# Opening of a recurrent-attention kernel on 8 cores: shared opening code, other order of weight loads, last transposes of chunk 1 moved

## Chip, cores and metric

The kernel runs on all 8 cores of one Trainium2 chip. The metric is the device time in microseconds of the slowest core. Each core has TensorE (PE, matmul), VectorE (DVE), ScalarE (ACT), GpSimd (POOL) and SyncE (SP), and 16 DMA engines that all its queues share.

## Reference

```python
xn = layernorm(x)                       # (4, 4096, 1024), over the last axis, eps 1e-5
k, v = xn @ Wk.T, xn @ Wv.T             # all weights 1024 x 1024
r = sigmoid(xn @ Wr.T)
kv = k * v
# along the sequence, per channel:
wkv_t   = state + exp(time_first) * kv_t
state   = exp(-exp(time_decay)) * state + kv_t
s = (r * wkv) @ Wo.T
W = sum_k weights[k] * W_ffn[ids[k]]    # 8 of 32 adapters mixed into one matrix
g = silu(xn @ W.T + mixed_bias)
out = x + s * g
```

## The kernel before, in words

Four sequences lie on four pairs of cores. The even core of a pair (the `Half` named `FIRST`) computes positions 0 to 2559 in five chunks of 512; the odd one (`SECOND`) first runs the recurrence alone over 2560 positions (five warm chunks, only k and v), and then computes the last 1536 in three chunks. `either` branches on the core's number, on every engine: the odd program stands first, the even one is the far arm.

A chunk is four tiles of 128 rows (`TPC` = 4). A tile goes through: SP loads x (512 KB, `load_rows`); DVE takes mean and variance (`stats`); POOL makes scale and shift (`scale_and_shift`, three small instructions); ACT normalizes to bf16 (`normalize`, L519); PE transposes eight blocks into a PSUM bank (`transposes`, L259); ACT, or DVE in chunk 0, copies them to `xnt` (`keep_transposed`, L524).

Then the chunk runs in eight slots, one for each block `eb` of 128 output channels; slot number n = 8 x chunk + eb. A slot is a k product and a v product of eight matmuls each (L265), on chunks that give output an r product too, and in some slots the eight transposes of a coming tile. For chunk 1 these are tiles 4 to 7, in slots 4 to 7, at the end of the slot (`tr_slot`, `tile_at`). Chunk 1 starts with a wait for the copies of all four:

```python
            if c:
                e.wait_ge(a_xnt, TPC * c)
```

ACT copies k out of PSUM, and after the r product makes the sigmoid (L550); then it copies transposed tiles and normalizes the next one, in the order written. DVE multiplies k and v (L436), scans (L443), and multiplies by r into `outr` (L460), then takes the statistics of a tile `lead` slots ahead (two on even, three on odd cores). All waits are on semaphores, and each engine runs its instructions in the order written.

The opening treats chunk 0 apart: products of slots 0 and 1 run in two halves of 256 columns between the transposes of tiles 0 to 3 (the head), and `spin` issues matmuls without use. Then come r of slot 0 and r of slot 1 (even cores), and slot 2.

Weights lie in `w_kvr`, one block per `eb`: k, v, r. POOL loads them as f32 and the DMA writes them as bf16. On even cores a load holds all three (768 KB written), on odd ones k and v (512 KB), and r comes later in two loads at slots 26 and 30 (`wr_at`). POOL issues load 0 when x tile 0 has landed, then scales tile 0, load 1, tile 1, load 2, tiles 2 and 3, loads 3 to 7. x tiles 4 to 8 are issued by SP when given weight loads have landed (`x_after`: even 2, 3, 4, 5, 6; odd 0, 1, 2, 3, 5). From slot 7 on POOL loads the adapters' weights (`load_mix`), which PE mixes into `pm` from slot 12 (13) on.

Of the kernel before, what the change touches and what calls it, by code (L numbers as in the profile page):

```python
# [9 lines left out]
BF16 = mybir.dt.bfloat16  # L10
# [5 lines left out]
P = 128  # L16
D = 1024
# [86 lines left out]
def first_rest():  # L104
# [3 lines left out]
    for i in range(len(full) - N_END):  # L108
# [5 lines left out]
             [(m, ob) for m in range(3) for ob in range(NB)], first_rest())  # L114
SECOND = Half(5, 3, 3, 2, [0, 1, 2, 3, 5],
              [13, 17, 21, 25, 29, 33, 37, 40, 43, 46, 49, 51, 54, 57, 60, 62],
              [26, 30], [50, 56],
              [], [("f", m, ob) for m in range(3) for ob in range(NB)][:-N_END])


def build_program():
# [122 lines left out]
    def tensor_program(e, half):  # L244
# [5 lines left out]

        def transposes(t, bank, upper):
            e.wait_ge(a_norm, t + 1)
            if t > TPC:
                e.wait_ge(a_xnt, t - TPC)
            elif t == TPC - 1:
                e.wait_ge(v_xnt, 1)
            for db in range(NB):
                to = bank if db < NB // 2 else upper
                tr = e.transpose(to[:, db * P:(db + 1) * P],  # L259
                                 xn[t % 2][:, db * P:(db + 1) * P], s_ident[:])  # L260
            tr.then_inc(t_tr, 1)
# [46 lines left out]
        for c in range(half.n_chunk):  # L308
            m = c - half.n_warm
            rows = xnt[half.xnt_slot(c)]  # L310
            if c:
                e.wait_ge(a_xnt, TPC * c)
            for eb in range(NB):
                n = NB * c + eb
                if n >= 2:
                    if c == 0:
                        e.wait_ge(q_w[eb], 16)
                    e.wait_ge(a_k, n - 1)
                    product(pk[n % 2], w_kvr, eb * W_EB, rows).then_inc(t_k, 1)
                    e.wait_ge(v_kv, n - 1)  # L320
                    product(pv[n % 2], w_kvr, eb * W_EB + D, rows).then_inc(t_v, 1)
                if m >= 0:
                    if half.wr_at and m == 0 and eb % 4 == 0:
                        e.wait_ge(q_wr[eb // 4], 16)
                    if NB * m + eb >= 2:
                        e.wait_ge(a_r, NB * m + eb - 1)
                    product(pr[n % 2], w_kvr, eb * W_EB + 2 * D, rows).then_inc(t_r, 1)
                t = tile_at(n, half.tiles())
                if t is not None:
                    transposes(t, pt, pt)  # L330
                if n in half.mix_at:
                    mix(half.mix_at[n])
# [181 lines left out]
    def scalar_program(e, half):  # L514
# [23 lines left out]
        for c in range(half.n_chunk):  # L538
            m = c - half.n_warm
            for eb in range(NB):  # L540
                n = NB * c + eb
                e.wait_ge(t_k, n + 1)
                if n >= 2:
                    e.wait_ge(v_kv, n - 1)
                e.copy(k_sb[n % 2][:], pk[n % 2][:]).then_inc(a_k, 1)  # L545
                if m >= 0:
                    e.wait_ge(t_r, NB * m + eb + 1)
                    if NB * m + eb >= 2:
                        e.wait_ge(v_outr, NB * m + eb - 1)
# [33 lines left out]
    def load_rows(e, t, at):  # L583
        e.dma_start(out=row_buf[at], in_=d_x[t * P:(t + 1) * P, :]).then_inc(q_x[at], 16)  # L584

    def sync_program(e, half):
        def load_xt(gi):
            kind, m, ob = half.rest[gi]
            done = (q_xt[half.xt_at(gi)] if gi < half.n_rest
                    else q_xt_end[gi - half.n_rest])  # L590
            e.dma_start(out=xt_sb[half.xt_at(gi)],
                        in_=d_xt[ob * P:(ob + 1) * P, half.cols(m):half.cols(m) + CH]
                        ).then_inc(done, 16)

        for t in range(1, half.tiles()):
            before = half.rows_before(t)
            if t < TPC:
                pass
            elif before is None:
                e.wait_ge(q_w[half.x_after[t - TPC]], 16)  # L600
            else:
                e.wait_ge(a_norm, max(before, t - LOOKAHEAD) + 1)
                e.wait_ge(q_x[half.rows_at(t)], 16 * half.rows_use(before))
            load_rows(e, t, half.rows_at(t))
        e.wait_ge(a_norm, half.tiles())
        for gi in range(6):
            load_xt(gi)
        for gi, (kind, m, ob) in enumerate(half.rest[:half.n_rest]):
            stored = q_out[gi % 4] if gi + 4 < half.n_rest else q_pre[gi + 4 - half.n_rest]
            e.wait_ge(v_y, gi + 1)  # L610
            e.dma_start(out=d_yt[ob * P:(ob + 1) * P, half.cols(m):half.cols(m) + CH],
                        in_=out_sb[gi % 4]).then_inc(stored, 16)
            if gi + 6 < len(half.rest):
                load_xt(gi + 6)

    def sync_ending(e):
# [15 lines left out]
        for i in range(2):  # L632
            e.wait_ge(q_last[i], 16)

    def gpsimd_program(e, half):
        def scale_and_shift(t):
            e.wait_ge(v_mv, t + 1)
            if t >= 2:
                e.wait_ge(a_norm, t - 1)
                e.wait_ge(g_nmr, t - 1)  # L640
            e.tensor_scalar(out=s_vep[t % 2][:], in0=s_mv[t % 2][:, 1:2], scalar1=EPS,  # L641
                            scalar2=1.0, op0=ALU.add, op1=ALU.mult).then_inc(g_vep, 1)
            e.wait_ge(g_vep, t + 1)
            e.tensor_tensor(out=s_rstd[t % 2][:], in0=s_vep[t % 2][:], in1=s_half[:],  # L644
                            op=ALU.pow).then_inc(g_rstd, 1)
            e.wait_ge(g_rstd, t + 1)
            e.tensor_scalar(out=s_nmr[t % 2][:], in0=s_mv[t % 2][:, 0:1],  # L647
                            scalar1=s_rstd[t % 2][:], scalar2=-1.0,
                            op0=ALU.mult, op1=ALU.mult).then_inc(g_nmr, 1)
# [7 lines left out]
        n_cols = 2 * D if half.wr_at else W_EB  # L657

        def load_w(eb):
            e.dma_start(out=w_kvr[:, eb * W_EB: eb * W_EB + n_cols],  # L660
                        in_=d_w[eb, :, 0:n_cols]).then_inc(q_w[eb], 16)

        e.memset(s_half[:], -0.5).then_inc(g_half, 1)
        e.wait_ge(g_half, 1)
        e.wait_ge(q_x[0], 16)
        load_w(0)
        scale_and_shift(0)
        load_w(1)
        scale_and_shift(1)
        load_w(2)  # L670
        scale_and_shift(2)
        scale_and_shift(3)
        for eb in range(3, NB):
            load_w(eb)
        e.wait_ge(t_warm, 1)
        for n in range(NB * half.n_chunk + len(half.ahead)):
            t = tile_at(n + half.lead, half.tiles())
            if t is not None:
                scale_and_shift(t)
            if n in MIX_BEGIN:  # L680
                e.wait_ge(t_v, n + 1)
                load_mix(MIX_BEGIN.index(n))
            if n in half.wr_at:
                h = half.wr_at[n]
                e.dma_start(
                    out=w_kvr[:].rearrange("p (b c) -> p b c", c=W_EB)
                    [:, 4 * h:4 * h + 4, 2 * D:W_EB],
                    in_=d_w[4 * h:4 * h + 4, :, 2 * D:W_EB].rearrange("b p c -> p b c")
                ).then_inc(q_wr[h], 16)
# [101 lines left out]
```

## Time and profile before

| what | value |
|---|---|
| median of 3 runs | 399.27 us (398.89 to 399.67) |
| the profiled execution's own time | 398.44 us |
| its longest span (core 4, even; core 1, odd) | 396.8 us; 396.7 us |
| shortest span of the 8 cores | 394.3 us |
| PE busy | 377.7 us (95%) |
| DVE, ACT, POOL busy | 254.8, 146.3, 65.7 us |

A span runs from a core's first instruction to its last. The time of an execution is 1.6 us above its longest span here. Times in the rows below are us from the start of the core's own span.

### The profile page before, as it was taken

The page shows a single profiled execution, that of the slowest core. Times are in us where ns is not written, and L with a number is a line of the kernel's source. Part 1 is how long each engine was busy: PE and PEld are TensorE (multiplying, and loading weights), DVE is VectorE, ACT ScalarE, POOL GpSimd, SP SyncE. Part 2 cuts the span into 40 slices and gives each one's busy share as a digit, 9 for nine tenths or more (in the row PEclk, how much of TensorE's full clock was granted, in tenths as well). Part 3 has the DMA queues.
Part 4 walks back from the last instruction along what each step waited for, and adds up shares of the span by engine and source line. Part 5 has one row for each costly group of instructions (what it writes and reads, how often), then busy time and mean ns, then how long its engine had stood idle before and what let it go on. Part 6 is the DMA issues. An engine that isn't in the chain of part 4 may idle for free.

```text
span 396.7 us, 6621 instructions; the slowest of 8 cores (394.3 to 396.8 us)
## 1 busy us (share of the span) xinstructions
PE 377.7 (95%) x2035; PEld 178.3 (45%) x2035; DVE 254.8 (64%) x428; ACT 146.3 (37%) x195; POOL 65.7 (17%) x129
## 2 busy tenths in 40 slices
PE   4399989999999999999999999999999999999995
PEld 1174544444454454444444444444444444444442
DVE  3449887876877777677777877666666633344443
ACT  2223754445445445535344444432222322222111
POOL 2422332132123123122122121110000000000000
PEclk9689999999999999999999999999999999999999
DMA  6999838763663899749247508987500154544522
GB/s 188 207 218 197 209 106 177 193 134 95 153 155 105 172 210 239 177 96 212 66 90 138 93 2 159 179 206 149 107 1 2 53 160 145 152 141 155 150 83 85
DMA packets 16795, 55.14 MB, mean 139 GB/s; under 512 B 2032, under 2 KB 2288, under 8 KB 14448
## 3 DMA queue, kind: packets, MB, share of 16 engines
q0 software_dynamic: 4800, 25.17, 36.1%
q1 hardware_dynamic: 11664, 29.37, 22.9%
q8 instruction: 19, 0.31, 0.3%
q14 instruction: 24, 0.20, 0.2%
q10 hardware_dynamic: 288, 0.10, 0.1%
HBM read 73.50 MB, written 6.29 MB: 201 GB/s over the span
## 4 chain that ended last, share of the span: by engine, by line
PE 93%; DMA 3%; SPq 1%; DVE 1%; issue 0%; ACT 0%; DVEq 0%; ACTq 0%
PE pv L265 38%; PE pk L265 29%; PE pk L356 10%; PE pr L265 10%; PE pt L259 3%; DMA outr<-x 3%; PE pm L278 2%; SPq L698 1%; DVE s_st L384 0%; SPq L584 0%; PE pr L259 0%; ACT xnt L524 0%; DVE y_sb L504 0%; ACT k_sb L573 0%; DVE xnt L397 0%
## 5 line engine op out<-in xcount | busy, mean ns | idle before, releaser
L265 PE MATMUL pk<-xnt,w_kvr 128*128 128x512 bf16 (+1 forms) x528 | 122.4, 375 | 6.2 <-DVE xnt L397 4.8
L265 PE MATMUL pv<-xnt,w_kvr 128*128 128x512 bf16 (+1 forms) x528 | 122.2, 375 | 0.0
L443 DVE TENSOR_TENSOR_SCAN y_sb<-s_dec,carry,kv_sb 128x512 f32<-128x512 f32 x64 | 82.2, 1285 | 5.5 <-DVE kv_sb L436 0.5
L265 PEld LDWEIGHTS pv<-xnt,w_kvr 128*128 128x128 bf16 x528 | 52.0, 99 | 59.2
L265 PEld LDWEIGHTS pk<-xnt,w_kvr 128*128 128x128 bf16 x528 | 49.5, 99 | 63.0 <-issue 13.6
L436 DVE TENSOR_TENSOR kv_sb<-k_sb,pv 128x512 f32<-128x512 f32 x64 | 44.0, 687 | 49.3 <-PE pv L265 47.9
L545 ACT COPY k_sb<-pk 128x512 f32<-128x512 f32 x64 | 37.5, 586 | 59.4 <-PE pk L265 59.4
L265 PE MATMUL pr<-xnt,w_kvr 128*128 128x512 bf16 x192 | 45.4, 379 | 0.0
L356 PE MATMUL pk<-xnt,w_m 128*128 128x512 bf16 x192 | 45.4, 379 | 0.0
L265 PE MATMUL pv<-outr,w_o 128*128 128x512 bf16 (+1 forms) x192 | 44.5, 375 | 0.0
L573 ACT ACTIVATE k_sb<-pk,s_bias 128x512 f32<-128x512 f32 x24 | 16.5, 687 | 62.4 <-PE pk L356 62.4
L524 ACT COPY xnt<-pt 128x1024 bf16<-128x1024 bf16 x28 | 28.3, 1010 | 30.1 <-PE pt L259 30.1
L550 ACT ACTIVATE r_sb<-pr 128x512 bf16<-128x512 f32 x24 | 14.3, 597 | 65.8 <-PE pr L265 65.8
L641 POOL TENSOR_SCALAR s_vep<-s_mv 128x1 f32<-128x1 f32 x32 | 5.9, 186 | 169.2 <-DVE s_mv L390 164.1
L384 DVE BATCH_NORM_STATS2 s_st<-outr 128x6 f32<-128x512 f32 x40 | 25.7, 684 | 6.5 <-DMA outr<-x 6.2
L519 ACT ACTIVATE xn<-outr,s_nmr,s_rstd 128x1024 bf16<-128x1024 f32 x20 | 24.8, 1239 | 11.7 <-POOL s_nmr L647 11.7
L265 PEld LDWEIGHTS pr<-xnt,w_kvr 128*128 128x128 bf16 x192 | 18.8, 98 | 22.6
L356 PEld LDWEIGHTS pk<-xnt,w_m 128*128 128x128 bf16 x192 | 18.8, 98 | 22.7
L265 PEld LDWEIGHTS pv<-outr,w_o 128*128 128x128 bf16 x192 | 18.8, 98 | 22.0
L647 POOL TENSOR_SCALAR s_nmr<-s_mv,s_rstd 128x1 f32<-128x1 f32 x32 | 25.6, 801 | 5.6 <-POOL s_rstd L644 5.6
L259 PEld LDWEIGHTS pt<-s_ident,xn 128*128 128x128 bf16 x236 | 15.6, 98 | 8.2 <-issue 1.6
L460 DVE TENSOR_TENSOR outr<-kv_sb,r_sb 128x512 bf16<-128x512 f32 x24 | 16.6, 692 | 4.1 <-DVE kv_sb L454 4.1
(55 smaller groups left out, 197.3 us busy)
## 6 DMA issues: line engine op xcount, KB each, us to landing
wst<-wsel POOLq DMA_DIRECT2D x16, 1024.0 KB, 9.5
outr<-x SPq DMA_DIRECT2D x20, 512.0 KB, 5.3
xbuf<-x SPq DMA_DIRECT2D x12, 512.0 KB, 8.5
xbuf<-xt SPq DMA_DIRECT2D x24, 256.0 KB, 3.0
w_kvr<-w POOLq DMA_DIRECT2D x8, 512.0 KB, 11.7
yt<-kv_sb SPq DMA_DIRECT2D x12, 256.0 KB, 2.1
yt<-y_sb SPq DMA_DIRECT2D x11, 256.0 KB, 2.1
w_kvr<-w POOLq DMA_DIRECT2D x2, 1024.0 KB, 17.4
```

The source lines that it names most:

```text
L259: tr = e.transpose(to[:, db * P:(db + 1) * P], xn[t % 2][:, db * P:(db + 1) * P], s_ident[:])
L265: mm = e.matmul(bank[:, lo:hi], weights[:, base + db * P: base + (db + 1) * P], moving[:, db * CH + lo: db * CH + hi], start=(db == 0), st ...
L356: mm = e.matmul(pk[gi % 2][:], w_m[:, db * D + ob * P: db * D + (ob + 1) * P], xnt[m][:, db * CH:(db + 1) * CH], start=(db == 0), stop=(db ...
L384: e.bn_stats(s_st[t % 2][:, 6 * h:6 * (h + 1)], row_buf[half.rows_at(t)][:, h * CH:(h + 1) * CH]).then_inc(v_stat, 1)
L436: e.tensor_tensor(out=kv_sb[n % 2][:], in0=k_sb[n % 2][:], in1=pv[n % 2][:], op=ALU.mult).then_inc(v_kv, 1)
L443: e.tensor_tensor_scan(out=y_sb[n % 2][:, 1:1 + CH], data0=s_dec[:, eb:eb + 1].broadcast_to((P, CH)), data1=kv_sb[n % 2][:], initial=carry ...
L460: e.tensor_tensor(out=outr[m][:, eb * CH:(eb + 1) * CH], in0=kv_sb[n % 2][:], in1=r_sb[n % 2][:], op=ALU.mult).then_inc(v_outr, 1)
L519: e.activation(xn[t % 2][:], row_buf[half.rows_at(t)], AF.Identity, bias=s_nmr[t % 2][:], scale=s_rstd[t % 2][:]).then_inc(a_norm, 1)
L524: e.copy(transposed(half, t), pt[:].rearrange("p (d t) -> p d t", t=P)).then_inc(a_xnt, 1)
L545: e.copy(k_sb[n % 2][:], pk[n % 2][:]).then_inc(a_k, 1)
L573: e.activation(k_sb[gi % 2][:], pk[gi % 2][:], AF.Silu, bias=s_bias[:, ob:ob + 1]).then_inc(a_silu if gi < half.n_rest else a_end, 1)
L647: e.tensor_scalar(out=s_nmr[t % 2][:], in0=s_mv[t % 2][:, 0:1], scalar1=s_rstd[t % 2][:], scalar2=-1.0, op0=ALU.mult, op1=ALU.mult).then_i ...
```

## The change

SP issues the loads of x tiles 0 and 1, waits for tile 0, and issues tiles 2 and 3, all ahead of its branch. POOL's opening (`gpsimd_opening`) stands ahead of its branch and is shared by both kinds of core: the first weight loads hold k and v only, and after load 3 a branch of its own gives odd cores loads 4 to 7, and even cores r weights as pairs of blocks (`load_r`) between the other loads. PE waits for a pair ahead of the r product of every other block of the first chunk that has r. On odd cores the r pairs are issued in slots 12, 20, 28 and 36. PE runs three more `spin` matmuls after the transposes of tile 1. The transposes of tile 7 (`LATE`) move from the end of slot 7 to between its k and v product, into the bank `pm`; ACT normalizes tile 7 right after the copy of k in slot 6, and copies its transposes right after the copy of k in slot 7.

```diff
+LATE = 2 * TPC - 1
...
-              [26, 30], [50, 56],
+              [12, 20, 28, 36], [50, 56],
...
-            if t > TPC:
+            if t > TPC and t != LATE:
                 e.wait_ge(a_xnt, t - TPC)
...
         transposes(1, head_bank[1], head_bank[1])
+        spin(3)
         e.wait_ge(v_xnt, 2)
...
                     product(pk[n % 2], w_kvr, eb * W_EB, rows).then_inc(t_k, 1)
+                    if n == LATE:
+                        transposes(LATE, pm[:].bitcast(BF16), pm[:].bitcast(BF16))
                     e.wait_ge(v_kv, n - 1)
...
-                    if half.wr_at and m == 0 and eb % 4 == 0:
-                        e.wait_ge(q_wr[eb // 4], 16)
+                    if m == 0 and eb % 2 == 0:
+                        e.wait_ge(q_wr[eb // 2], 16)
...
-                if t is not None:
+                if t is not None and t != LATE:
                     transposes(t, pt, pt)
...
                 e.copy(k_sb[n % 2][:], pk[n % 2][:]).then_inc(a_k, 1)
+                if n == LATE - 1:
+                    normalize(LATE)
+                if n == LATE:
+                    keep_transposed(LATE, pm[:].bitcast(BF16))
                 if m >= 0:
...
+    def load_kv(e, eb):
+        e.dma_start(out=w_kvr[:, eb * W_EB: eb * W_EB + 2 * D],
+                    in_=d_w[eb, :, 0:2 * D]).then_inc(q_w[eb], 16)
+
+    def load_r(e, i):
+        e.dma_start(
+            out=w_kvr[:].rearrange("p (b c) -> p b c", c=W_EB)
+            [:, 2 * i:2 * i + 2, 2 * D:W_EB],
+            in_=d_w[2 * i:2 * i + 2, :, 2 * D:W_EB].rearrange("b p c -> p b c")
+        ).then_inc(q_wr[i], 16)
+
+    def gpsimd_opening(e):
+        e.memset(s_half[:], -0.5).then_inc(g_half, 1)
+        e.wait_ge(g_half, 1)
+        e.wait_ge(q_x[0], 16)
+        load_kv(e, 0)
+        scale_and_shift(e, 0)
+        load_kv(e, 1)
+        scale_and_shift(e, 1)
+        load_kv(e, 2)
+        scale_and_shift(e, 2)
+        scale_and_shift(e, 3)
+        load_kv(e, 3)
+        with e.If(e.partition_id() % 2 == 1):
+            for eb in range(4, NB):
+                load_kv(e, eb)
+        with e.Else():
+            load_r(e, 0)
+            load_r(e, 1)
+            load_kv(e, 4)
+            load_kv(e, 5)
+            load_r(e, 2)
+            load_kv(e, 6)
+            load_kv(e, 7)
+            load_r(e, 3)
...
             load_rows(e, 0, 0)
+            load_rows(e, 1, 1)
+            e.wait_ge(q_x[0], 16)
+            load_rows(e, 2, 2)
+            load_rows(e, 3, 3)
             either(e, sync_program)
...
         def _(e):
+            gpsimd_opening(e)
             either(e, gpsimd_program)
```

## Rows read from the trace of the kernel before

**Rows 1.** Spans and mean granted clock of the cores

```profile
core 1: 396.7 us, clock 0.981
...
core 4: 396.8 us, clock 0.995
core 5: 394.4 us, clock 0.998
```

**Rows 2.** PE of core 4 in order: start, us, operation, [idle before <-releaser]

```profile
27.36 1.59 PE L265 MATMUL pk<-xnt,w_kvr 128*128 128x256 bf16 x8 [2.60 <-DMA w_kvr<-w]
...
34.70 3.62 PE L265 MATMUL pr<-xnt,w_kvr 128*128 128x512 bf16 x16
...
65.40 1.89 PE L265 MATMUL pk<-xnt,w_kvr 128*128 128x512 bf16 x8
...
72.64 1.89 PE L265 MATMUL pk<-xnt,w_kvr 128*128 128x512 bf16 x8 [1.46 <-ACT xnt L524]
```

**Rows 3.** PE of core 5 in order of time

```profile
15.41 1.03 PE L265 MATMUL pk<-xnt,w_kvr 128*128 128x256 bf16 x8 [1.93 <-DVE xnt L397]
...
23.51 1.89 PE L265 MATMUL pk<-xnt,w_kvr 128*128 128x512 bf16 x8
...
31.58 1.89 PE L265 MATMUL pk<-xnt,w_kvr 128*128 128x512 bf16 x8 [0.56 <-DMA w_kvr<-w]
...
36.89 1.89 PE L265 MATMUL pk<-xnt,w_kvr 128*128 128x512 bf16 x8 [1.25 <-DMA w_kvr<-w]
...
50.16 1.89 PE L265 MATMUL pk<-xnt,w_kvr 128*128 128x512 bf16 x8 [1.35 <-ACT xnt L524]
```

**Rows 4.** Chain of waits of core 4, opening: start, us, what

```profile
1.03 0.90 POOLq L698
...
3.79 4.13 issue
...
8.14 6.13 issue
```

**Rows 5.** DVE of core 4 in order of time

```profile
9.97 0.21 DVE L390 BATCH_NORM_AGGREGATE s_mv<-s_st 128x2 f32<-128x12 f32 x1
...
38.67 0.69 DVE L460 TENSOR_TENSOR outr<-kv_sb,r_sb 128x512 bf16<-128x512 f32 x1 [2.31 <-ACT r_sb L550]
...
64.16 1.28 DVE L384 BATCH_NORM_STATS2 s_st<-xbuf 128x6 f32<-128x512 f32 x2
```

**Rows 6.** Page, an odd core's queues: packets, MB, share of 16 engines' span

```profile
q0 software_dynamic: 4800, 25.17, 36.1%
q1 hardware_dynamic: 11664, 29.37, 22.9%
```

**Rows 7.** POOL of core 1 in order of time

```profile
46.16 0.83 POOL L647 TENSOR_SCALAR s_nmr<-s_mv,s_rstd 128x1 f32<-128x1 f32 x1 [0.18 <-POOL s_rstd L644]
```

**Rows 8.** ACT of core 1 in order of time

```profile
45.68 0.57 ACT L545 COPY k_sb<-pk 128x512 f32<-128x512 f32 x1
```

**Rows 9.** POOL of core 5 in order of time

```profile
8.20 0.57 POOL L644 TENSOR_TENSOR s_rstd<-s_vep,s_half 128x1 f32<-128x1 f32 x1
...
9.37 0.62 POOL L660 DMA_DIRECT2D w_kvr<-w  x1 [0.17 <-issue]
...
16.34 2.73 POOL L660 DMA_DIRECT2D w_kvr<-w  x5 [0.15 <-issue]
```

**Rows 10.** Stretches of core 4: engines' busy us (count), granted clock, DMA share, GB/s

```profile
24.80:27.30 2.50, 0.00 (x0) 0.00 (x0) 0.00 (x0) 0.00 (x0) 0.94 (x2) 1.00 1.05 133
27.30:31.20 3.90, 3.83 (x24) 3.03 (x25) 1.28 (x12) 0.79 (x2) 0.00 (x0) 0.56 0.99 143
...
22.40:33.00 10.60, 7.99 (x65) 6.55 (x66) 2.31 (x14) 2.62 (x4) 3.01 (x7) 0.84 1.01 149
```

**Rows 11.** ACT of core 4 in order of time

```profile
63.76 0.56 ACT L545 COPY k_sb<-pk 128x512 f32<-128x512 f32 x1
...
68.21 1.24 ACT L519 ACTIVATE xn<-xbuf,s_nmr,s_rstd 128x1024 bf16<-128x1024 f32 x1 [1.44 <-POOL s_nmr L647]
```

More of the change, by code:

```diff
@@ L181, in build_program @@
     q_w = [sem(f"q_w{i}") for i in range(NB)]
-    q_wr = [sem(f"q_wr{i}") for i in range(2)]
+    q_wr = [sem(f"q_wr{i}") for i in range(NB // 2)]
     q_wo = [sem(f"q_wo{i}") for i in range(2)]
@@ L520, in normalize, with keep_transposed @@
                          bias=s_nmr[t % 2][:], scale=s_rstd[t % 2][:]).then_inc(a_norm, 1)
-        def keep_transposed(t):
+        def keep_transposed(t, bank):
             e.wait_ge(t_tr, t + 1)
             e.copy(transposed(half, t),
-                   pt[:].rearrange("p (d t) -> p d t", t=P)).then_inc(a_xnt, 1)
+                   bank.rearrange("p (d t) -> p d t", t=P)).then_inc(a_xnt, 1)
         e.wait_ge(q_cst, 16)
@@ L552, in scalar_program @@
                 t = tile_at(n, half.tiles())
-                if t is not None:
-                    keep_transposed(t)
+                if t is not None and t != LATE:
+                    keep_transposed(t, pt[:])
                 t = tile_at(n + 1, half.tiles())
-                if t is not None:
+                if t is not None and t != LATE:
                     normalize(t)
@@ L593, in load_xt @@
                         ).then_inc(done, 16)
-        for t in range(1, half.tiles()):
+        for t in range(TPC, half.tiles()):
             before = half.rows_before(t)
-            if t < TPC:
-                pass
-            elif before is None:
+            if before is None:
                 e.wait_ge(q_w[half.x_after[t - TPC]], 16)
@@ L633, in sync_ending, with scale_and_shift @@
             e.wait_ge(q_last[i], 16)
-    def gpsimd_program(e, half):
[L636 to L649, printed above, removed]
+    def scale_and_shift(e, t):
+        e.wait_ge(v_mv, t + 1)
+        if t >= 2:
+            e.wait_ge(a_norm, t - 1)
+            e.wait_ge(g_nmr, t - 1)
+        e.tensor_scalar(out=s_vep[t % 2][:], in0=s_mv[t % 2][:, 1:2], scalar1=EPS,
+                        scalar2=1.0, op0=ALU.add, op1=ALU.mult).then_inc(g_vep, 1)
+        e.wait_ge(g_vep, t + 1)
+        e.tensor_tensor(out=s_rstd[t % 2][:], in0=s_vep[t % 2][:], in1=s_half[:],
+                        op=ALU.pow).then_inc(g_rstd, 1)
+        e.wait_ge(g_rstd, t + 1)
+        e.tensor_scalar(out=s_nmr[t % 2][:], in0=s_mv[t % 2][:, 0:1],
+                        scalar1=s_rstd[t % 2][:], scalar2=-1.0,
+                        op0=ALU.mult, op1=ALU.mult).then_inc(g_nmr, 1)
@@ L655, in load_mix @@
             e.dma_start(out=wst[u % 2][:], in_=d_wsel[u]).then_inc(q_mix[u % 2], 16)
[L657 to L674, printed above, removed]
         e.wait_ge(t_warm, 1)
@@ L678, in gpsimd_program @@
             if t is not None:
-                scale_and_shift(t)
+                scale_and_shift(e, t)
             if n in MIX_BEGIN:
@@ L683, in gpsimd_program @@
             if n in half.wr_at:
[L684 to L689, printed above, removed]
+                load_r(e, half.wr_at[n])
             if n in half.wo_at:
```

## The prediction

> **What bounds the kernel now.** I read the page first, then the spans of all cores, then TensorE in order of time on an even and an odd core, and last the chain of waits and the other engines in the opening. Even and odd cores run different programs, and the time is that of the slowest core. Both kinds end together: 396.8 us on core 4 (even), 396.7 us on core 1 (odd) [rows 1]. So a gain must come on both, and on the worst core of each.
>
> TensorE is the bound. After the border between chunk 0 and chunk 1 it never waits long, so each span is the start of chunk 1 plus a fixed rest: 396.8 - 72.64 = 324.2 us on even cores [rows 1, 2], 394.4 - 50.16 = 344.2 us on odd ones [rows 1, 3]. The whole question is therefore when chunk 1 starts, now at 72.6 us on the worst even core and, by 396.7 - 344.2, at 52.5 us on the worst odd core.
>
> On core 4 the opening has three parts. The chain of waits shows GpSimd (POOL) reading the core's number and branching for 2.8 us (1.03 to 3.79), then 4.13 and 6.13 us of "issue", in which it waits for nothing the profile shows; I read them as code being fetched after the jump to the far arm of the branch [rows 4]. So the first scales, and every weight load behind them, start after 14 us, though VectorE had tile 0's mean ready at 10.2 us [rows 5]. Next TensorE waits 2.60 us for the second weights, and only at 34.70 us reaches the first r product [rows 2]. Last comes a wait of 1.46 us at the border for the copy of tile 7 [rows 2].
>
> Odd cores fetch nothing there. Their opening is limited by transfers: on core 5, which starts quickest, TensorE waits for the fourth to sixth weights at the end (0.56 and 1.25 us shown), and 1.35 us at the border [rows 3].
>
> **The change, part by part: odd cores.** x tiles 1 to 3 come earlier; three more warming products stand after the second transposes; the transposes of tile 7 come between the k and v product of slot 7. Core 5 already starts its first product at 15.41 us, yet its sixth weight lands only at 36.89 us, and from there chunk 1 starts 13.3 us later [rows 3]. Up to there the transfers decide: an x tile of 512 KB costs 0.524 MB / (29.37 MB / (22.9% of 396.7 us)) = 1.6 us of all DMA engines, a k, v load 0.524 / (25.17 / (36.1% of 396.7)) = 3.0 us [rows 6]. One x tile drawn forward into the idle first microseconds gives 0 to 2 us: the sixth weight lands at 35 to 37 us. The border: the normalization of tile 7 can run when its shift is there, 46.16 + 0.83 = 47.0 us on core 1 [rows 7], against the copy of k of slot 6 at 45.68 + 0.57 = 46.25 us [rows 8]. ScalarE stands 0.7 us, the transposes of slot 7 come later than that, and v's 1.73 us cover the copy. The 1.35 us go. Chunk 1 starts at 35 to 37 + 13.3 - 1.35 = 47 to 49 us, span 391 to 393 us. The r weights of odd cores go from two loads in slots 26 and 30 to four in 12, 20, 28 and 36, for use from slot 40; the work of the chunks between hides them, and without it a load would cost some 3 us.
>
> **Even cores: the first r product.** POOL's opening now lies ahead of the branch, so the first weight is issued when x tile 0 lands, near 5 us, and the scales follow VectorE, whose own branch is not changed: 10.2 us plus 0.5 to the first power. Core 5 shows POOL unhindered: 8.1 us from its first power (8.20) to its fourth load (16.34) [rows 9]. So the fourth k, v load is issued at 18 to 19 us. TensorE by core 5: 15.41 - 8.20 = 7.2 us from the first power to the first product, and 23.51 - 15.41 = 8.1 us for the head [rows 3, 9]. It would come to the first r product at 10.7 + 7.2 + 8.1 = 26.0 us, against 34.70 now [rows 2].
>
> But the r weights no longer ride with k and v. The first pair is fifth in the queue, behind four k, v loads, a read of the core's number and a branch: issued at 18.6 + 2.8 = 21.4 us or later [rows 4, 9]. The queue is not empty then. Core 4 moved 149 GB/s of written weights while nothing else ran on its queues [rows 10], which makes 3.5 us for each 512 KB. The second load, issued near 11.9 us (10.7 plus core 5's 9.37 - 8.20), can land at about 18.5 us, the third at 22, the fourth, with some of x tile 4 beside it, at 26, the r pair, with the rest of it and x tile 5, at 31 us. On core 5 the fifth load landed at 31.58 us, with one x tile more ahead of it [rows 3]. Lower bound, with the engines never idle from 7.3 us (first issue plus 2): five loads at 3.0 and four x tiles at 1.6 make 28.7 us. Upper bound without a fetch: 33 us. I take 31.0, nearest to core 5's row.
>
> So TensorE stands about 5 us at the r product. After an idle stretch of 2.5 us core 4 was granted 0.56 of the clock over the next 3.9 us [rows 10], about the lower level of 1.2 GHz. A product of 1.73 us then takes 3.45: 1.7 us more until the first sigmoid. The Trainium skill ("TensorE: Matmul & The Clock Gate", "HAM oscillation") says that such waits for DMA return the array to half clock; the trace agrees with 0.56, and without the drop the sum would be 1.7 us smaller.
>
> **Even cores: tile 7.** VectorE is behind TensorE there and runs without a gap from the first outr at 38.67 us on; its statistics of tile 7 begin at 64.16 us [rows 5], so the normalization runs at 68.21 to 69.45 us, waiting for POOL's shift, wherever it stands in ScalarE's order [rows 11]. It now stands ahead of the sigmoid of slot 6 and the copy of tile 6, which wait behind it from 64.3 us. TensorE, which has slot 7's k product done at 67.12 us (65.40 + 1.72), waits for it at the moved transposes for 2.3 us; after them come 0.45 us of transposes, 1.73 of v and 1.73 of r. Chunk 1 would start at 73.4 us where it started at 72.64: the move costs 0.8 us here and saves none. Counted from the r product: 69.45 - 34.70 = 34.75, plus 3.9, makes 38.7 us.
>
> Sum: 31.0 + 1.7 + 38.7 = 71.4 us for chunk 1, 71.4 + 324.2 = 395.6 us of span. That is 1.2 us under core 4's 396.8 and 3 over the odd cores. The kernel that gave the profile ran in 398.44 us; the median of the runs is 399.27, 0.8 more. I forecast 399.27 - 1.2, rounded: 398.0 us. The warming products (three at 0.22 to 0.43 us) lie in the wait for VectorE's copy of tile 1; uncovered they would cost 0.7 to 1.3 us ahead of a product that then waits for r anyhow. The later r pairs and weights come 3 to 4 us apart where TensorE uses them 5.2 us apart: no stall.
>
> **Rivals.** *The clock holds or the pair lands early.* At 28.7 us and full clock the even cores give 28.7 + 38.7 + 324.2 = 391.6, the odd ones 391 to 393: time 393.5 to 396. For it: core 5 kept its clock over a wait of 1.93 us [rows 3]; against it, a stall of 3 us or more remains. 0.2.
>
> *Slower: the branch inside POOL's opening costs a fetch.* It lies ahead of the first r pair. With 4.13 to 6.13 us [rows 4] the issue goes to 25.5 or 27.5 us; a load on an idle queue then takes 6.5 to 8 us, so the pair lands at 32 to 35.5 us, and the span is 396.6 to 400.1: time 399.1 to 402.6. It is slower than before from a landing at about 33 us on. The Trainium skill ("Runtime: NRT & Kernel Launch", "Instruction fetch mechanics") says that only a jump out of the window of code already loaded stalls; by that rule a jump over four loads is free and the sum stands, and rows 4 show only far jumps. 0.2.
>
> *No change.* The even cores land near 32 us and eat their whole gain: 396.4 to 397.4 of span, 399 to 400 us. 0.15.
>
> **How the numbers follow.** My case (landing 29.8 to 31.8 us, 396.9 to 398.9 us) has 0.45. Its likeliest is 398.0. The range of 394.4 to 401.0 leaves out the quickest part of the first rival and the dearest part of the second. This kernel's runs tell 0.2% (0.8 us) from no change. Faster: 0.33 of my case and 0.2 = 0.53. Same: 0.12 + 0.12 + 0.02 = 0.26. Slower: 0.18 of the branch and 0.03 = 0.21.
>
> **What would show it.** On even cores: POOL's first load near 5 us and its fifth near 21.5; a TensorE wait of about 5 us for the r weights; a granted clock near 0.5 after it; a wait of about 2 us at the transposes of tile 7, and none at the border. On odd cores: chunk 1 at 47 to 49 us. The forecast is wrong if the r pair lands under 29 us, if VectorE's start itself moves by a microsecond (its code is fetched while more transfers run), or if an odd core ends last.

## The result, and the profile after

The change made the kernel slower by 0.7%: 401.24 us median against 399.05, 14 executions each, ratio 1.0069 with its 95% interval [1.0052, 1.0087]. The forecast was 398.0 us, range 394.4 to 401.0. The profiled execution, 403.71 us, is the longest of the 14 (399.89 to 403.71), so its even cores are rather late; a time is its longest span plus 1.6 to 1.8 us.

The even cores do it: one of them ended last in all 14 executions. The slowest even core has a median span of 399.6 us, the slowest odd one 395.9. The spans, as in [rows 1] (the other even cores 396.5 to 397.8):

```profile
core 1: 392.7 us, clock 0.997
...
core 4: 402.0 us, clock 0.987
core 5: 394.6 us, clock 0.997
```

PE of core 4 in order of time, as in [rows 2]:

```profile
35.91 4.95 PE L266 MATMUL pr<-xnt,w_kvr 128*128 128x512 bf16 x16 [8.93 <-DMA w_kvr<-w]
...
67.94 1.89 PE L266 MATMUL pk<-xnt,w_kvr 128*128 128x512 bf16 x8
72.15 0.61 PE L260 MATMUL pm<-s_ident,xn 128*128 128x128 bf16 x8 [2.32 <-ACT xn L523]
72.59 3.42 PE L266 MATMUL pv<-xnt,w_kvr 128*128 128x512 bf16 x8
...
77.73 1.89 PE L266 MATMUL pk<-xnt,w_kvr 128*128 128x512 bf16 x8
```

The pattern is the forecast's: TensorE is early (26.98 us), waits for the first r pair, works at less than full clock, waits 2.32 us at the moved transposes, and has no wait at the border. Chunk 1 plus the fixed rest is still the span: 77.73 + 324.2 = 401.9. The landing is off: 35.8 us for 31.0. On the other even cores the first r product starts at 32.7 to 33.3 us.

GpSimd of core 4, to be held against [rows 9], and the chain of waits of its opening, against [rows 4]:

```profile
6.03 0.67 POOL L657 DMA_DIRECT2D w_kvr<-w  x1 [4.87 <-DMA outr<-x]
...
13.14 0.62 POOL L657 DMA_DIRECT2D w_kvr<-w  x1 [0.17 <-DVE s_mv L394]
...
19.60 0.61 POOL L657 DMA_DIRECT2D w_kvr<-w  x1 [0.15 <-issue]
25.80 1.43 POOL L661 DMA_DIRECT2D w_kvr<-w  x2 [5.59 <-issue]
```

```profile
3.83 5.56 issue
9.45 0.48 DVE wst L396
...
19.58 0.63 POOLq L679
20.21 3.60 issue
23.81 1.21 POOLq L679
25.19 0.61 issue
25.80 9.97 DMA w_kvr<-w
```

The first load is issued at 6.03 us (14.29 before), but the second has to wait for VectorE, which starts at 9.45 us, after 5.56 us of "issue". Over the even cores it starts at 8.4 to 9.7 us, before at 7.0 to 8.3. Queues of core 4 from 3.83 to 9.45 us, columns as in [rows 6]:

```profile
q1 hardware_dynamic: 395, 1.43, 78.2%
q8 instruction: 1, 0.02, 1.5%
q14 instruction: 2, 0.02, 1.1%
```

Packets of code (kind "instruction") move here, beside x tiles (q1); on no odd core does one move in the first 20 us. So reading this "issue" as code being fetched fits, though the trace doesn't say for which engine a packet is. GpSimd then stands for 5.59 us between the fourth load and the first r pair, where it reads the core's number (L679). VectorE of core 4, as in [rows 5]:

```profile
11.24 0.21 DVE L394 BATCH_NORM_AGGREGATE s_mv<-s_st 128x2 f32<-128x12 f32 x1
...
41.21 0.69 DVE L464 TENSOR_TENSOR outr<-kv_sb,r_sb 128x512 bf16<-128x512 f32 x1 [12.74 <-ACT r_sb L558]
...
66.71 1.28 DVE L388 BATCH_NORM_STATS2 s_st<-xbuf 128x6 f32<-128x512 f32 x2
```

Tile 7's statistics moved from 64.16 to 66.71 us along with the first `outr`, and the normalization with them, from 68.21 to 70.76 [rows 11]:

```profile
70.76 1.24 ACT L523 ACTIVATE xn<-xbuf,s_nmr,s_rstd 128x1024 bf16<-128x1024 f32 x1 [3.89 <-POOL s_nmr L652]
```

Stretches of core 4 (the wait for r, the r product, slot 7 behind its transposes), columns as in [rows 10]:

```profile
26.90:35.90 9.00, 0.08 (x1) 0.02 (x1) 1.40 (x3) 0.00 (x0) 3.93 (x7) 0.77 1.02 185
35.90:40.70 4.80, 4.79 (x17) 1.88 (x17) 0.00 (x0) 1.47 (x2) 0.00 (x0) 0.71 1.04 175
72.10:77.70 5.60, 5.55 (x24) 2.47 (x25) 3.43 (x7) 2.69 (x4) 1.61 (x4) 0.70 0.28 94
```

The DMA engines are full through the whole wait (share 1.02): the queue is not idle while the r pair is missing.

PE of odd core 5, as in [rows 3]:

```profile
17.82 1.03 PE L266 MATMUL pk<-xnt,w_kvr 128*128 128x256 bf16 x8 [0.96 <-DVE xnt L401]
...
34.41 1.89 PE L266 MATMUL pk<-xnt,w_kvr 128*128 128x512 bf16 x8 [1.41 <-DMA w_kvr<-w]
...
39.04 1.89 PE L266 MATMUL pk<-xnt,w_kvr 128*128 128x512 bf16 x8 [0.57 <-DMA w_kvr<-w]
...
48.56 0.61 PE L260 MATMUL pm<-s_ident,xn 128*128 128x128 bf16 x8
...
50.77 1.89 PE L266 MATMUL pk<-xnt,w_kvr 128*128 128x512 bf16 x8
```

The border's 1.35 us are gone, but here the first product is 2.4 us later than before. Cores 1 and 3 begin chunk 1 at 48.5 and 48.7 us, inside the forecast's 47 to 49; cores 5 and 7 at 50.8 and 52.1, because tile 0 itself lands late, as VectorE of core 5 shows:

```profile
4.70 0.07 DVE L397 MEMSET carry<- 128x8 f32 x1
7.76 1.29 DVE L388 BATCH_NORM_STATS2 s_st<-outr 128x6 f32<-128x512 f32 x2 [3.00 <-DMA outr<-x]
```

### The profile page after: what moved, and what is told of

It is laid out like the page before. It is cut to its first block, busy times and chain, and to the rows that moved or that the text cites. A ratio compares the mean times of both kernels' runs of the same rounds, so it can differ in the third digit from the quotient of the medians.

```text
span 402.0 us, 6264 instructions; the slowest of 8 cores (392.7 to 402.0 us)
## 1 busy us (share of the span) xinstructions
PE 375.5 (93%) x1942; PEld 173.7 (43%) x1942; DVE 229.4 (57%) x400; ACT 139.2 (35%) x203; POOL 42.0 (10%) x95
## 4 chain that ended last, share of the span: by engine, by line
PE 82%; issue 6%; DVE 6%; DMA 2%; ACT 1%; DVEq 1%; POOL 1%; POOLq 1%; ACTq 0%
PE pv L266 31%; PE pk L360 17%; PE pr L266 15%; PE pk L266 14%; DMA w_kvr<-w 2%; PE pm L279 2%; DVE s_st L388 2%; DVE y_sb L447 2%; PE pt L260 2%; DVE kv_sb L458 1%; DVEq L717 1%; ACT xn L523 1%; POOLq L679 0%; POOL s_rstd L649 0%; DVE kv_sb L440 0%
## 5 line engine op out<-in xcount | busy, mean ns | idle before, releaser
L266 PE MATMUL pr<-xnt,w_kvr 128*128 128x512 bf16 x320 | 77.0, 385 | 8.9 <-DMA w_kvr<-w 8.9
L266 PE MATMUL pv<-xnt,w_kvr 128*128 128x512 bf16 (+1 forms) x336 | 77.5, 374 | 0.0
L266 PE MATMUL pk<-xnt,w_kvr 128*128 128x512 bf16 (+1 forms) x336 | 76.1, 369 | 0.2
L360 PE MATMUL pk<-xnt,w_m 128*128 128x512 bf16 x320 | 71.7, 379 | 0.8 <-ACT w_kvr L570 0.8
L266 PE MATMUL pv<-outr,w_o 128*128 128x512 bf16 (+1 forms) x320 | 71.5, 376 | 0.0
L266 PEld LDWEIGHTS pr<-xnt,w_kvr 128*128 128x128 bf16 x320 | 31.6, 99 | 48.2 <-issue 11.9
L447 DVE TENSOR_TENSOR_SCAN y_sb<-s_dec,carry,kv_sb 128x512 f32<-128x512 f32 x40 | 51.4, 1285 | 1.6
L440 DVE TENSOR_TENSOR kv_sb<-k_sb,pv 128x512 f32<-128x512 f32 x40 | 27.5, 688 | 39.2 <-PE pv L266 38.6
L266 PEld LDWEIGHTS pv<-xnt,w_kvr 128*128 128x128 bf16 x336 | 33.1, 99 | 36.7 <-issue 1.4
L266 PEld LDWEIGHTS pk<-xnt,w_kvr 128*128 128x128 bf16 x336 | 31.5, 98 | 38.4 <-issue 6.5
L360 PEld LDWEIGHTS pk<-xnt,w_m 128*128 128x128 bf16 x320 | 31.2, 98 | 38.8 <-issue 1.3
L266 PEld LDWEIGHTS pv<-outr,w_o 128*128 128x128 bf16 x320 | 31.1, 98 | 37.7 <-issue 1.3
L464 DVE TENSOR_TENSOR outr<-kv_sb,r_sb 128x512 bf16<-128x512 f32 x40 | 27.7, 693 | 21.1 <-ACT r_sb L558 13.8
L458 DVE SCALAR_TENSOR_TENSOR kv_sb<-kv_sb,s_eu,y_sb 128x512 f32<-128x512 f32 x40 | 29.7, 743 | 0.2 <-issue 0.2
L570 ACT COPY w_kvr<-pv 128x512 f32<-128x512 f32 x24 | 14.1, 587 | 27.6 <-PE pv L266 27.6
L388 DVE BATCH_NORM_STATS2 s_st<-xbuf 128x6 f32<-128x512 f32 x28 | 17.9, 682 | 0.0
```

The lines of the kernel that those rows point to most:

```text
L266: mm = e.matmul(bank[:, lo:hi], weights[:, base + db * P: base + (db + 1) * P], moving[:, db * CH + lo: db * CH + hi], start=(db == 0), st ...
L360: mm = e.matmul(pk[gi % 2][:], w_m[:, db * D + ob * P: db * D + (ob + 1) * P], xnt[m][:, db * CH:(db + 1) * CH], start=(db == 0), stop=(db ...
L388: e.bn_stats(s_st[t % 2][:, 6 * h:6 * (h + 1)], row_buf[half.rows_at(t)][:, h * CH:(h + 1) * CH]).then_inc(v_stat, 1)
L440: e.tensor_tensor(out=kv_sb[n % 2][:], in0=k_sb[n % 2][:], in1=pv[n % 2][:], op=ALU.mult).then_inc(v_kv, 1)
L447: e.tensor_tensor_scan(out=y_sb[n % 2][:, 1:1 + CH], data0=s_dec[:, eb:eb + 1].broadcast_to((P, CH)), data1=kv_sb[n % 2][:], initial=carry ...
L458: e.scalar_tensor_tensor(out=kv_sb[n % 2][:], in0=kv_sb[n % 2][:], scalar=s_eu[:, eb:eb + 1], in1=y_sb[n % 2][:, 0:CH], op0=ALU.mult, op1= ...
```

## Experiments

The theory to begin with: the first r pair, fifth in GpSimd's queue, lands too late on even cores, and the change is slower for that alone. The rivals: a fetch or a read at the branch; the move of tile 7; the clock; the x loads ahead of SP's branch. Below, R is the start of the first r product on the even cores of the profiled execution, c1 the start of chunk 1 (span less 324.2), and every ratio is to the kernel before.

**e1, tile 7 moved on odd cores only** (`half.late` replaces `LATE` in seven places):

```diff
+        self.late = LATE if n_warm else None
...
-            if t > TPC and t != LATE:
+            if t > TPC and t != half.late:
```

> The changed kernel, with tile 7's transposes moved on odd cores only. Theory (the r pair lands late, and the move of tile 7 adds a stall of its own on even cores): the wait for r stays (33 to 36 us), the wait of 1.2 to 2.3 us at tile 7 and the half clock after it go, the wait of 1.46 us at the border is back; chunk 1 starts 0.5 to 2 us earlier on even cores, time 399.5 to 400.7 us, 0.5 to 1.7 under the changed kernel. Rival (the move is harmless, the loads alone cost): no difference, 401.2 us.

Measured: 400.0 us, 1.0041 [1.0023, 1.0058]; R 32.2 to 33.1, border wait 1.46 us again, c1 - R 39.5 to 40.4 us against 39.1 to 41.9 with the move. Still slower, so the move of tile 7 is not the main cause. It is part of it: by these ratios (1.0041 for 1.0069) it has about 0.3 of the 0.7%, though the two intervals overlap a little. e6 below finds the same size on the kernel before.

**e2, the branch ahead of the wait for x tile 0**, both arms with the whole opening in its order:

```diff
-        e.wait_ge(q_x[0], 16)
-        load_kv(e, 0)
...
         with e.If(e.partition_id() % 2 == 1):
+            e.wait_ge(q_x[0], 16)
+            load_kv(e, 0)
...
         with e.Else():
+            e.wait_ge(q_x[0], 16)
+            load_kv(e, 0)
...
```

> The changed kernel, with POOL's inner branch ahead of its wait for x tile 0, and the whole opening in both arms; order of loads as in the changed kernel. Theory (reading the core's number and branching under traffic holds the fifth load back by 1.8 to 7.3 us): fifth load right behind the fourth, within 0.7 us; r pair lands at 30 to 32.5 us on all even cores, the worst even span falls from about 400 to 397.5, time 399 us. Rival (the queue is full anyhow, the branch costs nothing): the fifth load is issued earlier but lands as before, 33 to 36 us, time 401.2 us. Rival (the arm costs a fetch of 4 to 6 us like the far arm of before): first load at 8 us or later.

Measured: 400.62 us, 1.0047 [1.0028, 1.0066]. GpSimd and PE of core 2:

```profile
5.52 0.67 POOL L657 DMA_DIRECT2D w_kvr<-w  x1 [4.36 <-DMA outr<-x]
...
19.88 0.61 POOL L657 DMA_DIRECT2D w_kvr<-w  x1 [0.15 <-issue]
20.49 1.44 POOL L661 DMA_DIRECT2D w_kvr<-w  x2
```

```profile
33.69 5.14 PE L266 MATMUL pr<-xnt,w_kvr 128*128 128x512 bf16 x15 [6.47 <-DMA w_kvr<-w]
```

No fetch shows at the branch (GpSimd waits for x tile 0, not for code), the r pair is issued right behind the fourth load, and R is still 32.0 to 33.7. Fifth in the queue, the pair lands at 31.9 to 33.2 us whether it is issued at 20 us or, as on cores 0, 2 and 6 with the change, at 22 to 24: the time of its issue is not what decides. The ratio is not clear of the changed kernel's.

**e3, e2 with the first r pair third in the queue:**

```diff
         with e.Else():
...
             scale_and_shift(e, 1)
+            load_r(e, 0)
             load_kv(e, 2)
             scale_and_shift(e, 2)
             scale_and_shift(e, 3)
-            load_kv(e, 3)
-            load_r(e, 0)
             load_r(e, 1)
+            load_kv(e, 3)
             load_kv(e, 4)
```

> As e2_branch_early, and on even cores the first r pair is the third load, ahead of k, v loads 2 and 3, the second r pair ahead of load 3. Theory (place in the queue is the cost): TensorE waits for r 0 to 1.5 us instead of 3.5 to 9, reaches the first r product at 25 to 28 us, even spans 389 to 393 us; odd cores end last, time 396 to 398 us. Rival (the even cores are bound by total transfer rate): the wait moves to the next weights, and the even spans stay above 395 us, time 399 us or more.

Measured: 397.56 us, 0.997 [0.9955, 0.9984]: from e2's 1.0047 to faster than before, by the order of the loads alone. PE of core 6:

```profile
26.87 3.62 PE L266 MATMUL pr<-xnt,w_kvr 128*128 128x512 bf16 x16
...
49.27 3.57 PE L266 MATMUL pr<-xnt,w_kvr 128*128 128x512 bf16 x8 [4.74 <-DMA w_kvr<-w]
...
67.38 0.61 PE L260 MATMUL pm<-s_ident,xn 128*128 128x128 bf16 x8
```

No wait at the first r product, full clock (3.62 us), R at 25.9 to 29.1. The pair lands at 23.6 to 25.5 us, some 8 us earlier than in e2, though it is issued only 4 to 6 us earlier (14.1 to 15.5 us). A wait of 3.4 to 4.7 us appears in slot 4, at the third r pair, ninth in this order. It absorbs the wait at tile 7, and leaves the even spans of the profile at 392.4 to 395.4 us, above the 389 to 393 that were expected.

**e4, x tiles 1 to 3 back behind SP's branch:**

```diff
...
             load_rows(e, 0, 0)
-            load_rows(e, 1, 1)
-            e.wait_ge(q_x[0], 16)
-            load_rows(e, 2, 2)
-            load_rows(e, 3, 3)
             either(e, sync_program)
```

> The changed kernel, with the loads of x tiles 1 to 3 behind SP's branch as before. Theory (the early x loads delay tile 0 and the code of the other engines by 1 to 2 us): x tile 0 lands at 4.7 to 6 us instead of 5.6 to 7.8, VectorE of even cores starts at 7 to 8.3 us instead of 8.4 to 9.7, the even spans fall by 1 us, time 400.2 us. Rival (the early x loads help): x tile 1 lands 2 us later and the time is the same or up to 1 us longer.

Measured: 402.55 us, 1.0111 [1.0065, 1.0156]. VectorE of the even cores starts at 6.8 to 8.4 us again and odd tile 0 comes at 4.7 to 5.7, so the early x loads do delay both; but x tiles 2 and 3 now lie among the weights, and the first product of the even cores starts at 19.2 to 23.1 us. The rival of this run came nearer: the early x loads don't cost time on balance, and seem to help, though 1.0111 is not clear of the changed kernel's 1.0069.

**e5, e3 with every r pair ahead of the slot that needs it** (r pair 2 ahead of k, v 5, pair 3 ahead of k, v 7):

```diff
             load_kv(e, 4)
-            load_kv(e, 5)
             load_r(e, 2)
+            load_kv(e, 5)
             load_kv(e, 6)
-            load_kv(e, 7)
             load_r(e, 3)
+            load_kv(e, 7)
```

> As e3_r0_third, with the third r pair ahead of k, v load 5 and the fourth ahead of load 7: the order in which TensorE uses them. Theory (each wait of the even cores is the place of an r pair in the queue): the wait of 3.4 to 4.7 us for the third pair falls to under 1 us, a wait of at most 2 us for load 5 takes its place, the even spans are 390 to 393 us, and the odd cores, at 393 to 396 us, end last: time 397 us, 0 to 1 under e3. Rival (total transfer rate): the next weights are as late as the pair was, even spans stay at 394 to 395 us, time 397.6 us.

Measured: 398.27 us, 0.9977 [0.9961, 0.9993]. The wait for the third pair is gone, and three even cores wait 1.4 to 2.6 us for k and v of slot 5 instead. Even spans 391.9 to 393.3, odd ones 393.6 to 396.0: the odd cores end last now (in 8 of 11 executions), so the time does not fall below e3's, as it was expected to. The two longest are those with tile 0's statistics at 7.5 to 7.6 us instead of 5.4 to 6.2.

**e6, the kernel before with the move of tile 7 alone:**

```diff
...
                     product(pk[n % 2], w_kvr, eb * W_EB, rows).then_inc(t_k, 1)
+                    if n == LATE:
+                        transposes(LATE, pm[:].bitcast(BF16), pm[:].bitcast(BF16))
...
                 e.copy(k_sb[n % 2][:], pk[n % 2][:]).then_inc(a_k, 1)
+                if n == LATE - 1:
+                    normalize(LATE)
+                if n == LATE:
+                    keep_transposed(LATE, pm[:].bitcast(BF16))
...
```

> The kernel before with nothing but the move of tile 7's transposes, on both kinds of core. Theory (the statistics of tile 7 come late from VectorE on even cores): odd cores lose their wait of 1.35 us at the border; even cores lose theirs of 1.46 us and wait 2.3 us at tile 7 instead, with some half clock after it: their chunk 1 starts 0.8 to 2.4 us later, time 399.7 to 401.3 us. Rival (the move does what it looks like): even and odd spans 1.4 us shorter, time 397.5 us.

Measured: 400.76 us, 1.0024 [1.0004, 1.0043]. PE of core 4:

```profile
65.82 0.98 PE L260 MATMUL pm<-s_ident,xn 128*128 128x128 bf16 x8 [2.30 <-ACT xn L522]
66.60 3.23 PE L266 MATMUL pv<-xnt,w_kvr 128*128 128x512 bf16 x8
...
71.39 1.89 PE L266 MATMUL pk<-xnt,w_kvr 128*128 128x512 bf16 x8
```

All even cores wait 2.30 us; c1 - R is 38.5 to 38.8 us on three, 0.6 to 0.9 over the 37.94 of core 4 before [rows 2] (37.7 to 37.9 on cores 2 and 6, and 38.7 on core 0, which has a stretch at a granted clock of 0.81), and 40.15 on core 4, where the granted clock falls to 0.5 behind the wait (v takes 3.23 us). So the move costs 0.6 to 0.9 us where the clock holds and 2.2 us where it falls. Odd cores lose their border wait.

**e7, e2 with k, v and r in one load of 768 KB on even cores**, as before the change:

```diff
+    def load_kvr(e, eb):
+        e.dma_start(out=w_kvr[:, eb * W_EB: (eb + 1) * W_EB],
+                    in_=d_w[eb]).then_inc(q_w[eb], 16)
...
```

> The changed kernel with POOL's branch ahead of its wait for x tile 0, and the even cores' weights loaded as before, k, v and r of a block in one load of 768 KB; no load of r alone on even cores. Theory (the split of r is what fails, the early start of the loads is good): no wait for r; the second load lands near 23 us, TensorE waits about 1.5 us for it, reaches the first r product at 27 to 29 us, chunk 1 starts at 66 to 68 us, even spans 390 to 392.5 us, time 396.5 to 398 us set by the odd cores. Rival (transfer rate): the loads come 5 to 5.6 us apart and the later ones are late: waits of 1 us or more at each slot, even spans 394 us or more.

Measured: 399.16 us, 1.0004 [0.999, 1.0018]. R 28.5 to 31.3, even spans 391.2 to 395.7, no wait for r; odd cores end last in the profile (393.5 to 396.7) and in 8 of 11 executions, so the time is above the 396.5 to 398 expected. A queue with less ahead of the first r frees the even cores too.

**e8, twenty matmuls without use ahead of the wait for r on even cores**, to hold the clock:

```diff
+                    if not half.n_warm and n == 0:
+                        for _ in range(20):
+                            e.matmul(pm[:], wst[0][:, 0:P], wst[0][:, 0:CH],
+                                     start=True, stop=True)
```

> The changed kernel with 20 matmuls without use (4.3 us at full clock) ahead of the wait for the first r pair on even cores, into a free bank. Theory (the wait drops the clock, and the first r product at half clock moves VectorE and with it tile 7): r lands as before, its first product takes 1.7 to 2.4 us instead of 2.6 to 3.4, chunk 1 starts 0.7 to 1.7 us earlier on even cores, time 399.8 to 400.6 us. Rival (the clock costs nothing, since transfers decide later too): chunk 1 starts as in the changed kernel, time 401.2 us.

Measured: 401.58 us, 1.0063 [1.0038, 1.0088]. PE of core 2:

```profile
36.04 3.62 PE L266 MATMUL pr<-xnt,w_kvr 128*128 128x512 bf16 x16
...
70.93 0.99 PE L260 MATMUL pm<-s_ident,xn 128*128 128x128 bf16 x8 [2.31 <-ACT xn L527]
71.71 1.91 PE L266 MATMUL pv<-xnt,w_kvr 128*128 128x512 bf16 x4
```

The r product runs at full clock (3.62 us against 5.75 on this core without the matmuls), yet c1 - R stays (40.4 us for 40.4): the wait at tile 7 grows from 1.84 to 2.31 us and the clock falls there. The price is only moved, as the rival had it.

**e9, x tile 1 issued after x tile 0 has landed:**

```diff
             load_rows(e, 0, 0)
-            load_rows(e, 1, 1)
             e.wait_ge(q_x[0], 16)
+            load_rows(e, 1, 1)
             load_rows(e, 2, 2)
```

> The changed kernel with x tile 1, too, issued only when tile 0 has landed. Theory (tile 1 right behind tile 0 delays tile 0 by 1 to 2.5 us): statistics of tile 0 on odd cores begin at 4.7 to 6.2 us on all of them, none at 7.2 to 7.8; odd spans 392 to 394 us, none at 395 to 397; even cores still wait for r, even spans 0 to 1 us shorter, time 400.2 to 401.2 us. Rival (chance of the run): odd cores at 7 us and later are seen here too.

Measured: 403.44 us, 1.0134 [1.0077, 1.0192]. The first step of the theory held, and the time went the other way. VectorE of core 2:

```profile
7.40 0.68 DVE L388 BATCH_NORM_STATS2 s_st<-outr 128x6 f32<-128x512 f32 x1
...
11.14 1.29 DVE L388 BATCH_NORM_STATS2 s_st<-outr 128x6 f32<-128x512 f32 x2 [2.16 <-DMA outr<-x]
...
18.24 1.29 DVE L388 BATCH_NORM_STATS2 s_st<-outr 128x6 f32<-128x512 f32 x2 [5.50 <-DMA outr<-x]
...
23.67 1.29 DVE L388 BATCH_NORM_STATS2 s_st<-outr 128x6 f32<-128x512 f32 x2 [3.18 <-DMA outr<-x]
```

VectorE does start earlier, at 6.7 to 7.1 us on even cores for 8.4 to 9.7, and tile 0 is ready at 4.7 to 5.7 on all odd ones. But on core 2 x tiles 2 and 3 land at 18.1 and 23.5 us (core 4 with the change: 10.0 and 11.4), 12.0 and 16.3 us after their issue, beside weights issued at 6.19, 10.68 and 14.40 us. Their scales hold GpSimd's fourth load until 22.9 to 27.1 us. The Trainium skill ("DMA: Bandwidth & Descriptors", "Issuing engines are not separate DMA queues") says that transfers of all issuers interleave on the same engines; the trace agrees: SP's 512 KB took 16.3 us beside GpSimd's.

**e10, e11 and e12: the same edit on e5, on e7, and on e7 with tile 7 moved on odd cores only.**

> e5_demand_order with x tile 1 issued only when tile 0 has landed. Theory: no odd core's tile 0 lands late, odd spans 391.5 to 394 us, even spans 391.5 to 393.5 us, time 395.5 to 396.5 us, 1.5 to 2.5 under e5 and 2.5 to 3.5 under the kernel before. Rival (odd cores are bound by transfers whenever tile 0 lands): odd spans stay up to 396 us, time 398 us.

> e7_kvr_together (k, v and r of a block in one load on even cores) with x tile 1 issued only when tile 0 has landed. Theory: odd spans 391.5 to 394 us, even spans 391 to 392.5 us with 2.3 us of wait at tile 7, time 395 to 396.5 us. Rival: as for e10, odd spans to 396 us, time 398.5 us.

> e11_kvr_x1 with tile 7's transposes moved on odd cores only. Theory (the move costs even cores 0.6 to 2.2 us where they don't wait for r): even spans 390 to 391.5 us with the wait of 1.46 us at the border back; the odd cores end last, time as e11 or up to 0.7 us shorter. Rival (the move helps even cores where r is not late): even spans 0.5 us or more longer than in e11.

Measured: 400.64 us, 1.0048 [1.0024, 1.0072]; 406.0 us, 1.0169 [1.0136, 1.0202]; 403.29 us, 1.0102 [1.007, 1.0134]. All three miss the time expected and lose to their parent: on even cores the first product starts at 20.1 to 29.6 us where e5 had 18.9 to 21.1. Tile 0 is ready at 4.7 to 6.3 us on all 12 odd cores, so x tile 1 beside it is what makes it late at times; holding x tile 1 back costs more than that.

e12 against e11 also prices tile 7, since they differ in nothing else: without the move on even cores the time falls from 406.0 to 403.29 us. In the profiles c1 - R is 37.7 to 37.8 us, against 40.0 to 40.4 on the three cores of e11 where the clock falls behind the wait (v takes 3.1 to 3.6 us) and 38.6 on the fourth.

**e13, the core's number read early, the branch left in place:**

```diff
     def gpsimd_opening(e):
+        kind = e.partition_id() % 2
...
-        with e.If(e.partition_id() % 2 == 1):
+        with e.If(kind == 1):
```

> Same as the changed kernel, but GpSimd reads the core's number into a register ahead of its first wait, and only the comparison and the branch stay between the fourth and the fifth load. Theory (the read of the number, two loads of a word each, is what takes 1.8 to 7.3 us there): the fifth load is issued within 1 us of the fourth on even and odd cores alike, at 19 to 21 us on even cores; the first r product still starts only at 32 to 34 us, bounded by the queue; time 400.3 to 400.9, as with the branch moved ahead. Rival (the jump to the far side of the branch fetches code): the gap stays at 3 us or more on even cores and goes on odd ones only; the first r product stays at 33 to 36 us; time 401 to 402.

Measured: 401.65 us, 1.0069 [1.0045, 1.0093]. GpSimd and PE of core 0:

```profile
21.15 0.61 POOL L657 DMA_DIRECT2D w_kvr<-w  x1 [0.15 <-issue]
21.88 1.43 POOL L661 DMA_DIRECT2D w_kvr<-w  x2
```

```profile
34.21 6.52 PE L266 MATMUL pr<-xnt,w_kvr 128*128 128x512 bf16 x16 [5.72 <-DMA w_kvr<-w]
```

The gap shrinks to 0.12 us with the jump still there, so it was the read, not a fetch at the far arm. The changed kernel's own trace agrees: on core 4 only weights moved from 19.6 to 25.8 us, and no packet of code, as the one queue in use shows:

```profile
q0 software_dynamic: 249, 0.93, 102.0%
```

The Trainium skill ("Runtime: NRT & Kernel Launch", "Instruction fetch mechanics") says that a taken branch stalls for a fetch when its target lies outside the window of code already loaded. The trace agrees: this jump over four loads shows no stall. And nothing is gained: issued at 19.3 to 21.9 us, the pair gives R at 32.5 to 34.3. The time, 401.65, is above the 400.3 to 400.9 that was expected.

**e14, e5 with tile 7 moved on odd cores only** (the edits of e1 and e5 together):

> The demand order (first r pair third in the queue, each later pair ahead of its slot), with the move of tile 7 on odd cores alone. Theory (odd cores end last in the demand order, so nothing on even cores counts any more): even spans fall or stay at 391 to 393.5, the odd ones stay at 393.5 to 396, the time is that of the demand order, 397.6 to 398.6. Rival (the wait at tile 7 on even cores still sets the end in some executions): time 397.0 or less.

Measured: 398.01 us, 0.9972 [0.9954, 0.9991]. Even spans 391.0 to 393.6, odd ones 393.9 to 395.9; an odd core ended last in 10 of 11 executions. e3, e5 and e14 beat both kernels, by 0.23 to 0.3% against before, and can't be told from one another.

## Why the prediction was wrong

**The bound and the frame held.** Chunk 1 plus 324.2 us gives every even span. Odd cores became shorter in the profile (392.7 to 396.6 us, before 394.4 to 396.7), even ones set the end.

**The step that failed: "the r pair, with the rest of it and x tile 5, at 31 us".** The r pair landed at 32.2, 32.9, 33.1 and 35.8 us on the four even cores, and R was 32.7 to 35.9 us. The forecast took one landing for all four, and the latest sets the time.

The first part of the miss is the start of the weights' run. The second load was issued at 12.1 to 13.4 us and not 11.9, since VectorE started 1 to 2 us later than before, and took 6.9 to 8.8 us to land where the forecast had 6.6; on core 0 x tile 3 was still under way until 17.2 us. So it landed at 19.0 to 21.4 us for 18.5. In e13, without the read, core 0's weights landed at 21.6, 24.7, 29.0 and 34.1 us from the second to the r pair, core 2's at 19.6, 23.2, 26.4 and 32.0, for 18.5, 22, 26 and 31 forecast: the spacing was right, the offset 0.4 to 3.1 us short. The prediction had named VectorE's start as what could break it, but kept 10.2 us as its time.

**The read of the core's number was mis-sized too,** 2.8 us for 1.8 to 7.3 with transfers under way. On core 4 the issue came at 25.8 us and not 21.4: 2.8 us by the read, the rest by a fourth load that came 1.0 us later than taken and its own 0.6. There the fourth load landed 1.2 us late (27.2 us for 26), and the pair 8.6 us behind it where the forecast had 5: on this core, the last of its execution, the late issue weighs more than the offset. The pair's 35.8 us is later than on any core of e13 (at most 34.2). Over whole executions, though, e13 shows no gain.

**The rival that gave the right time had the wrong cause.** A fetch at the branch was to give 399.1 to 402.6 us. e2 and e13 show no such fetch. The break-even it named, a landing at about 33 us, is if anything too late: e2 with R at 32.0 to 33.7 is already slower (1.0047), e3 with 25.9 to 29.1 faster (0.997).

**Clock and tile 7 held as a sum.** Forecast were 1.7 + 38.7 = 40.4 us from the landing to chunk 1; measured from R 39.1, 40.4, 41.9 and 40.0. That the sum is so near is in part luck, as the parts don't add as put: on core 2 the r product lost 2.1 us and tile 7 waited 1.84, and e8 shows that with the first price gone the second returns in full. Core 4 paid both (4.95 us for r, 3.42 for v). The price of tile 7's move alone, 0.8 us by a wait of 2.3, is what e6 measured on three cores: 0.6 to 0.9 by 2.30. But the forecast put the clock behind this wait at nothing, and where it falls the move costs 2.2 us (e6, core 4).

**Odd cores: half right.** The border's wait went, and the four r loads are hidden. Chunk 1 began at 48.5 and 48.7 us on two cores and at 50.8 and 52.1 on the others, where x tile 0, beside x tile 1, was ready at 7.3 to 7.8 us (4.7 to 6.1 before). It cost nothing, as even cores ended last; in most executions of e5 and e14 the odd cores set the time.

**Still open:** why tile 0 is ready at 5.1 to 6.2 us on some odd cores and at 7.2 to 8 on others under the same code; why VectorE of core 4 starts only after 5.56 us of "issue", with the first packet of code at 6.44 us; and why a wait of 2.3 us drops the clock on one core and not on another. The three added warming products were not tried by themselves; on core 4 they end at 18.6 us, 0.2 us behind the copy of tile 1.

## What to carry to other kernels

Work drawn ahead of a full queue gains only up to the next transfer in it: write down the order in which the consumer needs the loads and count what lies ahead of each, since the place of the first r pair decided its landing here (R 32 to 34 us fifth, 26 to 29 third), and issuing it at 20 us instead of 23, fifth all the same, did not. When a change makes the first microseconds busier, size every start in them anew, code and register reads included. A wait removed at one place can come back at the next, so price them as a chain and not as terms.

## What the runs showed of the hardware

Reading the core's number on GpSimd took 2.8 us with its branch in the quiet first microseconds, and over the eight cores 1.8 to 7.3 us under DMA traffic (core 4: 0.63, 3.60 and 1.21 us). A TensorE wait of the same 2.3 us at tile 7 left the clock alone in one place (e5, core 2: the v product behind it 1.89 us) and was followed by a granted clock of 0.5 in another (e6, core 4: 3.23 us). A 512 KB x load took 4.5 us as the first transfer and 12.0 to 16.3 us beside weight loads (e9, core 2). Packets of code moved in the first 20 us on even cores, whose program is the far arm of the branch, and on no odd core.
